# First-shift parts on VectorE, one transfer for the first biases, and the last residual added to the experts' input

### What is the reference?

```python
x = x + tanh(g_xattn[0]) * attention_0(layernorm(x), ctx)   # 16 heads of 8, mask of (16, 56, 1500)
x = x + tanh(g_ffn[0])   * experts_0(layernorm(x))          # 8 experts, 128 -> 512 -> 128, top 1
x = x + tanh(g_xattn[1]) * attention_1(layernorm(x), ctx)   # one mask for all batches
x = x + tanh(g_ffn[1])   * experts_1(layernorm(x))          # top 2, with its own norm and residual

def experts_1(x):
    xn = (x - mu) / sqrt(var + 1e-5) * gamma + beta
    out = 0
    for e in range(8):
        h = gelu(xn @ W1[e] + b1[e])
        out = out + gate[e] * (h @ W2[e] + b2[e])
    return x + out
```

### What does the change do?

The four parts of the first shift of each layer are made by VectorE instead of GpSimd. The first biases of all eight experts are loaded by one transfer for each layer, into a buffer of their own size and with their own semaphore, instead of one transfer for each of the 16 stages. In layer 1 the residual times the gate is added to `x_sb` at units 34 and 35 of the experts, and the last update adds the experts' output, straight from PSUM, to that.

```diff
-        b1_sb = sb("b1_sb", [P, 2, FC])
+        b1_sb = sb("b1_sb", [P, E, FC])
...
-            def load_b1(sp, m):
-                sp.dma_start(b1_sb[:, m % 2, :], fb1[m % E]).then_inc(s[f"w1_in{m % 2}"], 16)
+            def load_b1(sp):
+                sp.dma_start(b1_sb[:, :, :], fb1.rearrange("e p c -> p e c")).then_inc(s["b1_in"], 16)
...
+            def dve_first_parts(dve):
+                used = slice(0, 64 + S)
+                hi, mid, lo = (m_part[used, :, i, :] for i in range(3))
+                dve.wait_ge(s["max_negated"], 1)
+                nc.vector.tensor_copy(hi, m_rest[used, :, :]).then_inc(s["shift_hi_ready"], 1)
+                dve.wait_ge(s["shift_hi_ready"], 1)
+                nc.vector.tensor_tensor(m_rest[used, :, :], m_rest[used, :, :], hi, ALU.subtract)\
+                    .then_inc(s["shift_rest_ready"], 1)
+                dve.wait_ge(s["shift_rest_ready"], 1)
+                nc.vector.tensor_copy(mid, m_rest[used, :, :]).then_inc(s["shift_mid_ready"], 1)
+                dve.wait_ge(s["shift_mid_ready"], 1)
+                nc.vector.tensor_tensor(lo, m_rest[used, :, :], mid, ALU.subtract)\
+                    .then_inc(s["shift_lo_ready"], 1)
...
                     for m in range(2):
-                        for load in ("load_w1", "load_b1", "load_w2"):
-                            hd[load](sp, m)
+                        hd["load_w1"](sp, m)
+                        hd["load_w2"](sp, m)
+                    hd["load_b1"](sp)
...
                     for b in range(B):
-                        pool_shift(pool, b)
+                        if b > 0:
+                            pool_shift(pool, b)
...
                     dve_shift(dve, 0)
+                    dve_first_parts(dve)
                     dve_queries(dve, q_far, slice(QA, NTOK), 3, 2)
...
                 sp.wait_ge(s["hidden_ready"], U * (m - 1))
                 hd["load_w1"](sp, m)
-                sp.wait_ge(s["gelu_ready"], U * (m - 1))
-                hd["load_b1"](sp, m)
                 sp.wait_ge(s["y_added"], U * (m - 1))
                 hd["load_w2"](sp, m)
...
-                    pe.wait_ge(h[f"w1_in{m % 2}"], 32 * (m // 2) + 32)
+                    pe.wait_ge(h[f"w1_in{m % 2}"], 16 * (m // 2) + 16)
...
                 if L == 1:
-                    r = resid[:, 4 * i:4 * i + 4, :].rearrange("r t d -> r (t d)")
-                    dve.wait_ge(h["resid_ready"], 4 * i + 4)
-                    nc.vector.tensor_tensor(r, y, r, ALU.add).then_inc(s["y_summed"], 1)
-                    dve.wait_ge(s["y_summed"], i + 1)
-                    y = r
+                    dve.wait_ge(s["x_summed"], i + 1)
                 nc.vector.scalar_tensor_tensor(v, y, tg[0:TR, 2 + L:3 + L], v, ALU.mult, ALU.add)\
                     .then_inc(s["x_updated"], 1)
...
+            def add_residual(dve, i):
+                v = x_sb[:, 4 * i:4 * i + 4, :].rearrange("r t d -> r (t d)")
+                r = resid[:, 4 * i:4 * i + 4, :].rearrange("r t d -> r (t d)")
+                dve.wait_ge(h["resid_ready"], 4 * i + 4)
+                nc.vector.scalar_tensor_tensor(v, r, tg[0:TR, 3:4], v, ALU.mult, ALU.add).then_inc(s["x_summed"], 1)
...
+                if L == 1 and n in (34, 35):
+                    add_residual(dve, n - 34)
...
+                    act.wait_ge(h["b1_in"], 16)
                     for n in range(UNITS):
...
-                                             bias=b1_sb[:, n // U % 2, n % U:n % U + 1]).then_inc(s["gelu_ready"], 1)
+                                             bias=b1_sb[:, n // U % E, n % U:n % U + 1]).then_inc(s["gelu_ready"], 1)
```

More of the change, by code:

```diff
@@ L285, in head @@
                 "gates_turned", "gates_copied", "gates_stored", "gates_used",
-                "w1_in0", "w1_in1", "w2_in0", "w2_in1")}
+                "b1_in", "w1_in0", "w1_in1", "w2_in0", "w2_in1")}
             fw1, fb1, fw2 = (fw1_0, fb1_0, fw2_0) if L == 0 else (fw1_1, fb1_1, fw2_1)
@@ L929, in pool_shift @@
                 pool.wait_ge(s["max_negated"], b + 1)
-                if b > 0:
-                    pool.wait_ge(s["shift_copied"], b)
+                pool.wait_ge(s["shift_copied"], b)
                 nc.gpsimd.tensor_copy(hi, m_rest[used, :, :]).then_inc(s["shift_hi_ready"], 1)
@@ L1349, in experts @@
             s = {n: sem(f"f{L}_{n}") for n in (
-                "hidden_ready", "gelu_ready", "gated_ready", "y_added", "y_copied", "y_turned", "y_summed", "x_updated",
+                "hidden_ready", "gelu_ready", "gated_ready", "y_added", "y_copied", "y_turned", "x_summed", "x_updated",
                 "out_stored", "gate_in0", "gate_in1")}
```

### What does the profiler show before the change?

The page is one execution under the profiler, slowest core; times in us unless marked ns, Lnnn a source line. Parts: engine busy times, 40 slices in busy tenths (PEclk is TensorE's granted clock), DMA queues, the critical chain, the costliest instruction groups (busy, mean ns, idle before and its releaser), DMA issues. The chain is left out here.

```text
span 1069.1 us, 36159 instructions
## 1 busy us (share of the span) xinstructions
PE 953.4 (89%) x15724; PEld 604.4 (57%) x15724; DVE 641.4 (60%) x917; ACT 616.0 (58%) x870; POOL 378.5 (35%) x517
## 2 busy tenths in 40 slices
PE   4167999999999988899965799999999999969998
PEld 3034666666666666455431466666666666735544
DVE  5766666666666665353336466666666666534643
ACT  6154666667666766354322466766667676643543
POOL 2745544554455500021004255544555444000000
PEclk8579999999999999899986899999999999989999
DMA  9885766667676634334514564665456663112342
GB/s 237 185 228 151 195 172 186 185 172 196 176 189 160 177 101 110 105 114 143 144 47 131 152 147 118 165 155 145 123 138 161 147 142 89 43 30 85 108 129 84
DMA packets 126132, 151.38 MB, mean 142 GB/s; under 512 B 23216, under 2 KB 112121, under 8 KB 125522
## 3 DMA queue, kind: packets, MB, share of 16 engines
q1 hardware_dynamic: 124110, 148.39, 52.0%
q10 hardware_dynamic: 1236, 0.45, 0.2%
q0 software_dynamic: 624, 0.17, 0.2%
HBM read 71.35 MB, written 0.67 MB: 67 GB/s over the span
## 5 line engine op out<-in xcount | busy, mean ns | idle before, releaser
L910 DVE TENSOR_REDUCE mx<-ring 120x2 f32<-120x1000 f32 x372 | 446.2, 1199 | 238.4 <-PE ring L639 238.3
L889 ACT ACTIVATE e_sb<-wide 128x896 f32<-128x896 f32 (+1 forms) x384 | 351.9, 917 | 200.8 <-PE wide L673 170.3
L696 PE MATMUL bank<-e_sb,v_sb 128*32 128x168 f32 (+1 forms) x3072 | 192.0, 320 | 4.7 <-issue 2.1
L639 PE MATMUL ring<-shared,q_all 64*56 64x500 bf16 x1488 | 152.4, 399 | 31.7 <-DVE mx L910 20.6
L673 PE MATMUL wide<-q_all,shared 64*128 64x56 bf16 x6144 | 152.0, 187 | 4.3 <-DMA q_all<-shift_sb 4.2
L1685 DVE TENSOR_TENSOR u_all<-ffb,e_sb 128x448 f32<-128x448 f32 x128 | 77.5, 638 | 122.7 <-DMA e_sb<-gate_scratch 95.1
L597 PE MATMUL bank<-ctx_sb,w_k 128*128 128x250 f32 x364 | 128.7, 440 | 8.3 <-DMA ctx_sb<-in_ctx_t 6.0
L1148 POOL TENSOR_TENSOR k_f<-k_f,k_hi 128x500 f32<-128x500 f32 x93 | 108.7, 1169 | 75.6 <-ACT k_f L847 69.3
L673 PEld LDWEIGHTS wide<-q_all,shared 64*128 64x128 bf16 x6144 | 109.4, 95 | 37.8 <-DMA q_all<-shift_sb 4.9
L608 PE MATMUL bank<-w_v,ctx_sb 128*128 128x128 f32 (+1 forms) x696 | 125.5, 305 | 0.0
L1473 PE MATMUL wide<-u_all,w_sb 128*128 128x448 f32 x256 | 117.0, 544 | 3.8 <-DVE u_all L1685 3.8
(11 more groups left out here) (207 smaller groups left out, 744.9 us busy)
## 6 DMA issues: line engine op xcount, KB each, us to landing
shared<-k_hi SPq DMA_DIRECT2D x288, 125.0 KB, 3.2
shared<-k_mid SPq DMA_DIRECT2D x192, 125.0 KB, 3.0
ctx_sb<-in_ctx_t SPq DMA_DIRECT2D x31, 750.0 KB, 5.4
shared<-k_lo SPq DMA_DIRECT2D x96, 125.0 KB, 3.2
mask_sb<-in_mask SPq DMA_DIRECT2D x102, 109.4 KB
ffb<-in_fw SPq DMA_DIRECT2D x32, 256.0 KB, 3.5
w_sb<-in_fw SPq DMA_DIRECT2D x32, 256.0 KB, 2.6
e_sb<-gate_scratch SPq DMA_DIRECT2D x32, 224.0 KB, 3.5
```

The source lines that it names most:

```text
L639: m = nc.tensor.matmul(dst[64 * pp:64 * pp + S, h, 0:TK], q_all[side, 2 * i + pp, q0:q0 + S], k_stack[side, b % NK, 2 * i + pp, cols], sta ...
L696: nc.tensor.matmul(acc[32 * j:32 * j + 32, 0:3 * S], v_sb[0:keys(c), b % 2, c, j, 0:32], e_sb[0:keys(c), c % 3, 4 * S * j:4 * S * j + 3 * ...
L889: nc.scalar.activation(e_sb[0:keys(c), c % 3, :].rearrange("k (p h q) -> k p h q", h=2, q=S), wide[c % 2][0:keys(c), :, 0:4 * TR].rearrang ...
L910: nc.vector.tensor_reduce(out=mx[0:64 + S, b % 2, n // 4, n % 4, :], in_=ring_at(k)[0:64 + S, :, 0:TK], axis=AX, op=ALU.max).then_inc(s["r ...
```

### What were the times without the change?

| | before |
|---|---|
| median of 3 runs | 1080.73 us |
| the profiled execution: its time | 1070.91 us |
| the profiled execution: its span | 1069.1 us |
| PE busy | 953.4 us (89%) |
| VectorE (DVE) busy | 641.4 us (60%) |
| ScalarE (ACT) busy | 616.0 us (58%) |
| GpSimd (POOL) busy | 378.5 us (35%) |
| HBM read, written | 71.35 MB, 0.67 MB |
| mean granted TensorE clock | 0.949 of full speed |

### What was expected?

The tensor engine sets the pace in both attention stretches once batches run; the change acts where it idles. Gains of 1.7 + 1.5 + 1.5 + 0.7 = 5.4 us take 1080.7 to about 1075 us, range 1067 to 1082.

### What happened to the run time?

Faster: a run takes 0.73% less time than it did.

| | before | after |
|---|---|---|
| median of 20 runs each | 1076.85 us | 1069.12 us |
| ratio, 95% interval | | 0.9927 [0.9906, 0.9948] |
| the profiled execution: its span | 1069.1 us | 1067.4 us |
| mean granted TensorE clock | 0.949 | 0.944 |

The account below looks back on a forecast made before the run.

Parts of the forecast that it names:

- Layer 0's first shift: Layer 0, before the first scores: parts on VectorE need about 1 us; ScalarE's stack fill limits the gain to some 1.7 us.
- Layer 1's first shift: Layer 1, before the first scores: VectorE slowed while GpSimd works, parts taken as 1.3 us, gain 1.5 us.
- The bias transfers: Layer 0's experts: TensorE waits for biases behind the weights; one to two microseconds gained there, nothing elsewhere.
- The last residual: Very end of the kernel: the 0.69 us addition leaves, the new one has room at units 34 and 35; 0.7 us.
- VectorE's parts might be stretched to 0.85 us each: Both first shifts: GpSimd stretches them, no gain, far queries 3 us later per layer, 1085 us; slower by over 1%: 0.07.

### Why was the prediction right in direction and range, and which of its terms were not?

Forecast were 5.4 us out of 1080.7 (1075 us, 1067 to 1082); measured were 1069.12 against 1076.85 us, 7.7 us by the medians, ratio 0.9927 [0.9906, 0.9948]. The direction was as forecast, and the time lies in the range. Of the 5.9 us between 1075 and 1069.12, 3.9 are in the starting point: 1080.73 us was the median of 3 runs, 1076.85 is that of 20.

The main cause of the measured outcome is the time from the folded maxima of the first batch to its first scores. It was 9.5 us in layer 0 and 10.4 in layer 1 and is 6.5 and 7.3 after the change. With the shift's parts alone moved to VectorE the kernel took 1071.2 against 1075.98 us (ratio 0.9955 [0.9929, 0.9982]); with the whole change but the parts behind VectorE's far queries (the splitting of the later batches' queries) it took 1077.32 (0.9993 [0.9961, 1.0025]). What made the parts late before was not GpSimd's own speed: VectorE's far queries ran at the same time, and a part that began beside one lasted until that query ended (0.74 and 0.82 us for casts that take 0.19). With the parts left on GpSimd and only the far queries held back until they were done, the kernel took 1069.65 against 1079.01 us (0.993 [0.9897, 0.9964]). So the change gains by its order: the four short parts come first, the three long queries after them. Whether it also matters which engine makes the parts, these runs do not show, as the two intervals overlap.

The Trainium skill has a rule for this in "SBUF — State Buffer", section "SBUF: two separate sides": VectorE and GpSimd share a pair of ports. Against a GpSimd operation that reads SBUF, a VectorE operation with two inputs in SBUF needs that pair, and so does one in a two-port performance mode; whichever engine starts first holds it for the whole instruction, and the other fully blocks. The traces agree: in the kernel before, GpSimd's parts ended 0.05 us behind VectorE's queries, three times in layer 1, whatever their own length.

The stretch can be taken apart in the two profiles (us, before and after):

| from | to | layer 0 | layer 1 |
|---|---|---|---|
| maxima folded | maxima negated | 0.39, 0.77 | 1.07, 0.39 |
| maxima negated | transpose of the shift | 3.67, 0.87 | 2.59, 0.87 |
| transpose | first scores | 5.47, 4.88 | 6.76, 6.02 |
| | sum | 9.53, 6.52 | 10.42, 7.28 |

Only the middle row is the parts. It is 0.86 to 0.88 us in all six stretches in which VectorE makes them first. The negation lasts as long as the key split that runs beside it, and the last row changes with TensorE's clock and with the transfer that writes the shift, as the last section tells.

Point by point:

- *Layer 0's first shift is worth 1.7 us, not 3, as the copy on ScalarE has to wait for the fill of a stack.* The path failed. ScalarE did hold the copy (it came with the end of the fill, 0.6 us behind the transpose), but the first scores did not wait for it. Behind the transpose TensorE first makes the value projections, 4.9 us from transpose to scores, and the scores followed them with no wait, so TensorE's own order set their start. The two traces show 3.01 us less. This varies between executions: the stretch was 9.53 and 7.56 us in two profiles with no change to the shift, 7.40, 6.52 and 6.52 us in three with the parts on VectorE first. The means differ by 1.7 us, so where the forecast size is right it is so by luck, as the fill did not set it.
- *Layer 1's first shift is worth 1.5 us, as VectorE is slowed by GpSimd and the parts take 1.3 us.* The gain of the whole stretch was mis-sized: 3.14 us less in the two traces (10.42 to 7.28; 9.48 us in a further profile with no change to the shift, 7.24 and 7.23 in two with the parts on VectorE first). From negation to transpose, the part that the term was worked out for, 1.72 us were gained, near the forecast. The other 1.4 us are 0.68 of the negation, which met only the last 0.1 us of a key split this time, and 0.74 behind the transpose, where the wait for the shift's transfer fell from 1.75 to 0.67 us. The reason given was wrong as well: the parts took 0.17 us each, 0.8 us in all, and not 1.3. The row of the negation (0.85 us instead of 0.17) shows no slower VectorE but one held until GpSimd's key split had ended at 584.42, and behind the last split nothing was left to hold the parts. The same reading, turned round, would have shown that the far queries held the parts.
- *The bias transfers are worth 1 to 2 us.* In layer 0's experts this holds: from the first hidden product to the copy of the last output 115.66, 115.06 and 117.58 us in three profiles with one transfer for each stage, 113.63 to 114.29 us in four with one for all. For the kernel it is not shown: the bias change alone measured 0.9999 [0.9964, 1.0033], which leaves room for a gain of up to 3.9 us and for none. In these profiles about 1.5 us of it are missing again at the start of layer 1, as the last section tells.
- *The last residual is worth 0.7 us.* From the copy of the experts' last output to the store it took 2.78 us in all four profiles with the old addition and 2.05 us in all three with the new one: 0.73 us. No run timed this part alone.
- *VectorE's parts might be stretched to 0.85 us each, and the kernel slower.* No profile shows it; the parts took 0.17 us each in all four profiles with VectorE's parts. What was stretched there was the negation ahead of them, up to 0.94 us with the parts alone moved.

So the sum of 5.4 us was made of terms that erred both ways: 3.2 us forecast for the two shifts against 4.8 us measured with the parts alone and 6.15 us in the two traces, and 1.5 us for the biases against nothing shown. Whether the sum itself was low is not clear of the noise: the ratio's interval is 5.6 to 10.1 us, and the same kernel in 12 further runs measured 4.4 us by the medians.

### What carries over to other kernels?

Before a short chain is moved from GpSimd to VectorE, look at what VectorE does at that time: where rows of both engines end together again and again, one may be blocking the other, and putting the long operation behind the short chain with one wait may bring as much as the move. When one engine holds a step back, follow the consumer's own queue too; what counts is which of the two reaches the consumer last. Read one profiled execution by stretches between landmarks, and short ones: two executions of the changed kernel differed by 3.7 us in the start-up and by 10.1 us in one layer's attention, more than the whole effect.

### What did the runs show of the hardware that had not been expected?

Between the copy of layer 0's last expert output and the folded maxima of layer 1 the kernels with one bias transfer needed 35.95, 35.95, 35.43 and 35.96 us, those with one for each stage 34.82, 34.33 and 33.89. Up to 574 us the timelines of before and after run alike, 0.25 us apart; then TensorE's granted clock rises from its lower level, 1.2 GHz, to 2.4 GHz at different times. These are rows of windows (the stretch; busy time and instructions of each engine; PEclk, the granted clock; share and rate of the transfers), of the kernel before:

```profile
575.00:578.00 3.00, 2.81 (x12) 1.34 (x12) 1.94 (x3) 0.88 (x3) 2.77 (x3) 0.58 0.51 128
578.00:581.00 3.00, 1.85 (x12) 0.90 (x12) 3.00 (x3) 1.78 (x4) 2.50 (x4) 1.00 0.69 184
581.00:584.00 3.00, 0.40 (x4) 0.11 (x4) 2.93 (x5) 1.32 (x2) 2.86 (x4) 1.00 0.76 203
```

and of the changed kernel:

```profile
575.00:578.00 3.00, 2.81 (x12) 1.15 (x12) 1.94 (x3) 1.12 (x2) 2.69 (x3) 0.50 0.54 136
578.00:581.00 3.00, 2.83 (x12) 1.35 (x12) 1.94 (x3) 0.88 (x3) 2.66 (x3) 0.50 0.73 196
581.00:584.00 3.00, 0.81 (x8) 0.13 (x4) 3.00 (x3) 1.98 (x3) 2.50 (x4) 0.50 0.75 200
```

With TensorE equally busy up to 578 us (2.81 us in that window in both), the clock was rising there in one and had not risen by 584 us in the other, and the same four key projections then took 1.11 us in one and 2.03 in the other. That all four profiles with one bias transfer are the slower ones is seven profiles' evidence, not a mechanism; why the clock rises later there stays open.

The clock also moves the stretch from the transpose to the first scores. In layer 0 it took 4.41 to 5.62 us in the seven profiles, with no order by what was changed. In the profile with 4.41 us the clock was at 0.99 of full speed in the last 1.4 us; in that of the kernel before, with 5.47 us, at 0.57 in the last 1.6 us.

In layer 1 the transfer that writes the shift comes in as well. Where it was issued about 1 us ahead of the load of the next context (two profiles: the parts alone on VectorE, and the far queries held back) the first scores waited for nothing, and came 5.22 and 4.42 us behind the transpose. In the other five it was issued less than 0.2 us ahead of that load or 1.1 to 1.6 us behind it, and the scores waited 0.57 to 1.95 us for it. No run separates this order from the rest.
